# Mixing stage: 64x128 fp32 matmuls over pairs of heads replaced by 64x64 matmuls in four array quadrants, and the edges of table B copied

## What was changed

Each row h now has a matmul of its own, 64 stationary by 64 moving columns. The first row of a pair writes PSUM partitions 0 to 63, the second 64 to 127, so with the two halves of the contraction the matmuls go round four quadrants of the array. A chunk has 64 matmuls for 32. The result fills 256 columns of each bank for 512, so the evacuation takes two copies of 128x256 for four of 64x256, and the store two transfers for four. In the TensorE loop, the waits that depend on the loop's register come ahead of one small added matmul (64x128, two moving columns) whose result isn't used.

In table B the entries with i = 0 or j = 0 are entries of the factor tables; ScalarE copies them, and VectorE computes the inner 7x7 of each 8x8.

```diff
@@ SyncE
-            rows = x_dram.rearrange("(hh q m t) c (a j) -> q hh t (c a) m j", hh=2, q=NQ, t=2, j=64)
+            rows = x_dram.rearrange("(hh q m t) c (a j) -> q hh (t c a) m j", hh=2, q=NQ, t=2, j=64)
             with sp.Fori(0, NQ // 2) as it:
                 for s in range(2):
                     sp.wait_ge(evac, it * 2 + (s + 1))
                     for hh in range(2):
-                        for t in range(2):
-                            sp.dma_start(rows[it * 2 + s, hh, t], st[s][t * 64:(t + 1) * 64, hh, :, :]).then_inc(xd_out[s], 16)
+                        sp.dma_start(rows[it * 2 + s, hh], st[s][:, hh, :, :]).then_inc(xd_out[s], 16)
@@ ScalarE
+            def edge(q, s):
+
+                grid = bt[s][:].rearrange("p r h (i j) -> p (r h) i j", i=LE)
+                nc.scalar.activation(grid[:, :, 0, :], vtab[:, q].rearrange("p r (h j) -> p (r h) j", j=LE), ACT.Copy)
+                nc.scalar.activation(grid[:, :, 1:LE, 0], utab[:, q].rearrange("p r (h i) -> p (r h) i", i=LE)[:, :, 1:LE],
+                                     ACT.Copy).then_inc(edges, 1)
+
             def evacuate(n, s):
-                act.wait_ge(mixed, n + 1)
                 for hh in range(2):
-                    for t in range(2):
-                        rows = slice(t * 64, t * 64 + 64)
-                        src = banks[2 * s + hh][rows, :].rearrange("p (m t j) -> p m t j", t=2, j=64)[:, :, t, :]
-                        last = nc.scalar.activation(st[s][rows, hh, :, :], src, ACT.Copy)
+                    last = nc.scalar.activation(st[s][:, hh, :, :].rearrange("p m j -> p (m j)"),
+                                                banks[2 * s + hh][:, 0:4 * 64], ACT.Copy)
                 last.then_inc(evac, 1)
...
             with act.Fori(1, NQ // 2 - 1) as it:
                 for s in range(2):
                     act.wait_ge(b_ready, it * 2 + (s + 1))
                     act.wait_ge(g1_ready, it * 2 + (s + 1))
                     lefts(it * 2 + (s + 2), s)
-                    act.wait_ge(xd_out[s], it * 64)
+                    act.wait_ge(mixed, it * 2 + (s + 1))
+                    edge(it * 2 + (s + 2), s)
+                    act.wait_ge(xd_out[s], it * 32)
                     evacuate(it * 2 + s, s)
@@ VectorE
+            inner = [P, 2 * QH8, LE - 1, LE - 1]
+            tmp_grid = tmp[:, 0:2 * QH8 * (LE - 1) ** 2].rearrange("p (h i j) -> p h i j", i=LE - 1, j=LE - 1)
+
+            def inside(s):
+                return bt[s][:].rearrange("p r h (i j) -> p (r h) i j", i=LE)[:, :, 1:LE, 1:LE]
...
-                v.tensor_tensor(out, spread(0), row(vtab), ALU.mult)
+                v.tensor_tensor(inside(s), spread(0), row(vtab), ALU.mult)
...
-                v.tensor_tensor(tmp.rearrange("p (h i j) -> p h i j", i=LE, j=LE), spread(128), row(vrot),
-                                ALU.mult).then_inc(t2_done, 1)
+                v.tensor_tensor(tmp_grid, spread(128), row(vrot), ALU.mult).then_inc(t2_done, 1)
...
-                flat = bt[s][:].rearrange("p r h e -> p (r h e)")
-                v.tensor_tensor(flat, tmp, flat, ALU.add).then_inc(b_ready, 1)
+                v.tensor_tensor(inside(s), tmp_grid, inside(s), ALU.add).then_inc(b_ready, 1)
@@ TensorE
             def chunk(s):
                 for m in range(QH8 // 2):
-                    hs = slice(2 * m, 2 * m + 2)
-                    flat = lambda t, rows, r: t[rows, r, hs, :].rearrange("p h j -> p (h j)")
-                    halves = [(banks[2 * s + hh][:, m * P:(m + 1) * P], slice(hh * NS, (hh + 1) * NS)) for hh in range(2)]
                     for k, (g, r) in enumerate(((g1, 0), (g1, 1), (g2, 0), (g2, 1))):
-                        for dst, rows in halves:
-                            last = mmul(dst, flat(g[s], rows, r), flat(bt[s], rows, r), start=m == 0 and k == 0,
-                                        stop=m == QH8 // 2 - 1 and k == 3, skip_group_check=True)
+                        for t in range(2):
+                            for hh in range(2):
+                                rows = slice(hh * NS, (hh + 1) * NS)
+                                last = mmul(banks[2 * s + hh][t * 64:(t + 1) * 64, m * 64:(m + 1) * 64],
+                                            g[s][rows, r, 2 * m + t, :], bt[s][rows, r, 2 * m + t, :],
+                                            start=m == 0 and k == 0, stop=m == QH8 // 2 - 1 and k == 3,
+                                            skip_group_check=True)
                 last.then_inc(mixed, 1)
+
+            def lead(s):
+
+                pair = lambda t: t[s][0:NS, 0, 0:2, :].rearrange("p h e -> p (h e)")
+                mmul(banks[2 * s][:, 4 * P - 2:4 * P], pair(g1), pair(bt)[:, 0:2], start=True, stop=True, skip_group_check=True)
...
             with pe.Fori(1, NQ // 2) as it:
                 for s in range(2):
                     pe.wait_ge(b_ready, it * 2 + (s + 1))
+                    pe.wait_ge(edges, it * 2 + (s + 1))
                     pe.wait_ge(g1_ready, it * 2 + (s + 1))
                     pe.wait_ge(g2_ready, it * 2 + (s + 1))
                     pe.wait_ge(evac, it * 2 + (s - 1))
+                    lead(s)
                     chunk(s)
```

More of the change, by code:

```diff
@@ L317, in tower @@
         left_ready, t2_done = sem("left_ready"), sem("t2_done")
-        b_ready, g1_ready, g2_ready, mixed, evac, xd_out = (
-            sem("b_ready"), sem("g1_ready"), sem("g2_ready"), sem("mixed_ready"), sem("evacuated"),
+        b_ready, edges, g1_ready, g2_ready, mixed, evac, xd_out = (
+            sem("b_ready"), sem("b_edges"), sem("g1_ready"), sem("g2_ready"), sem("mixed_ready"), sem("evacuated"),
             [sem("xd_out0"), sem("xd_out1")])
@@ L389, in _ @@
                     for hh in range(2):
-                        for t in range(2):
-                            sp.dma_start(rows[it * 2 + s, hh, t], st[s][t * 64:(t + 1) * 64, hh, :, :]).then_inc(xd_out[s], 16)
+                        sp.dma_start(rows[it * 2 + s, hh], st[s][:, hh, :, :]).then_inc(xd_out[s], 16)
             for s in range(2):
-                sp.wait_ge(xd_out[s], 16 * 4 * (NQ // 2))
+                sp.wait_ge(xd_out[s], 16 * 2 * (NQ // 2))
             tokens_in = x_dram.rearrange("(t p) c d -> p t c d", t=TT)
@@ L601, in turn_p @@
                 nc.scalar.activation(pb[:, qs, 1, :], pa[:, qs, 0, :], ACT.Copy, scale=-1.0).then_inc(pb_done, 1)
+            def edge(q, s):
[3 more added lines that the diff above has]
+                                     ACT.Copy).then_inc(edges, 1)
             def evacuate(n, s):
-                act.wait_ge(mixed, n + 1)
                 for hh in range(2):
-                    for t in range(2):
-                        rows = slice(t * 64, t * 64 + 64)
-                        src = banks[2 * s + hh][rows, :].rearrange("p (m t j) -> p m t j", t=2, j=64)[:, :, t, :]
-                        last = nc.scalar.activation(st[s][rows, hh, :, :], src, ACT.Copy)
+                    last = nc.scalar.activation(st[s][:, hh, :, :].rearrange("p m j -> p (m j)"),
+                                                banks[2 * s + hh][:, 0:4 * 64], ACT.Copy)
                 last.then_inc(evac, 1)
             act.wait_ge(u_done, 1)
+            for s in range(2):
+                edge(s, s)
             act.wait_ge(mix_in, 16 * 6)
@@ L622, in _ @@
             for s in range(2):
+                act.wait_ge(mixed, s + 1)
+                edge(2 + s, s)
                 evacuate(s, s)
@@ L628, in _ @@
                     lefts(it * 2 + (s + 2), s)
-                    act.wait_ge(xd_out[s], it * 64)
+                    act.wait_ge(mixed, it * 2 + (s + 1))
+                    edge(it * 2 + (s + 2), s)
+                    act.wait_ge(xd_out[s], it * 32)
                     evacuate(it * 2 + s, s)
             for s in range(2):
-                act.wait_ge(xd_out[s], (NQ // 2 - 1) * 64)
+                act.wait_ge(mixed, NQ - 1 + s)
+                act.wait_ge(xd_out[s], (NQ // 2 - 1) * 32)
                 evacuate(NQ - 2 + s, s)
@@ L847, in _ @@
             times_mag(ptab, 2).then_inc(p_mag, 1)
+            inner = [P, 2 * QH8, LE - 1, LE - 1]
+            tmp_grid = tmp[:, 0:2 * QH8 * (LE - 1) ** 2].rearrange("p (h i j) -> p h i j", i=LE - 1, j=LE - 1)
+            def inside(s):
+                return bt[s][:].rearrange("p r h (i j) -> p (r h) i j", i=LE)[:, :, 1:LE, 1:LE]
             def grid_b(s, q, n):
-                out = bt[s][:].rearrange("p r h (i j) -> p (r h) i j", i=LE)
-                shape = [P, 2 * QH8, LE, LE]
                 def spread(col):
-                    return left[s][:, col:col + 128].rearrange("p (h i) -> p h i", i=LE).unsqueeze(3).to_broadcast(shape)
+                    return left[s][:, col:col + 128].rearrange("p (h i) -> p h i", i=LE)[:, :, 1:LE].unsqueeze(
+                        3).to_broadcast(inner)
                 def row(t):
-                    return t[:, q].rearrange("p r (h j) -> p (r h) j", j=LE).unsqueeze(2).to_broadcast(shape)
```

(18 more changed lines are left out.)

## The program it belongs to

```python
def _L0_tok_ref(C, log_dt, log_w_real, w_imag, L):   # H, N = 256, 64; L = 512
    dt = jnp.exp(log_dt)
    Cc = C[..., 0] + 1j * C[..., 1]                  # (8, H, N)
    w = -jnp.exp(log_w_real) + 1j * w_imag
    dtA = w * dt[:, None]                            # (H, N)
    K = dtA[:, :, None] * jnp.arange(L)
    Cm = Cc * (jnp.exp(dtA) - 1.0) / w
    K = jnp.einsum('chn,hnl->chl', Cm, jnp.exp(K))
    return 2 * K.real

h = _L0_tok_ref(x, L0_tok_log_dt, L0_tok_log_w_real, L0_tok_w_imag, 512)   # (8, 256, 512)
h = h + attention(layernorm(h))                      # 16 query heads, 4 key heads of 128
h = h + gated_update(layernorm(h))
```

## Baseline

| | |
|---|---|
| median of three runs | 862.8 us (862.48 to 863.54) |
| the profiled execution | 863.28 us, span 861.5 us |
| mean granted TensorE clock | 0.969 of full speed |
| busy share of the span | PE 89%, DVE 69%, ACT 53%, POOL 52% |
| chain that ended last | PE 77%, DVE 11%, POOL 6%, issue 3%, ACT 2%, DMA 1% |
| mixing matmuls on that chain (L1189) | 3% of the span |
| L1189, matmuls | 1024 records, 65.1 us busy |

### One profiled run, no edit

How to read it: one execution, slowest core, us unless ns; L and a number is a source line. 1 busy time by engine, 2 the same in 40 slices (tenths; PEclk the granted TensorE clock), 3 DMA queues, 4 the chain that set the end, 5 groups by cost and what they waited for, 6 DMA issues and landing times.

```text
span 861.5 us, 17620 instructions
## 1 busy us (share of the span) xinstructions
PE 766.9 (89%) x5880; PEld 706.6 (82%) x5880; DVE 594.4 (69%) x1618; ACT 457.3 (53%) x1243; POOL 449.8 (52%) x669
## 2 busy tenths in 40 slices
PE   0059975889999999999999999999999999999985
PEld 0058875779999999999999999999999998998762
DVE  7958983767776666566656565666565777777877
ACT  6324432656666565656656565655656555545421
POOL 0196761555454574644457474444565655656513
PEclk9999986889999999999999999999999999999996
DMA  9004335010001010200001020000010000000001
GB/s 201 0 1 70 62 63 220 25 37 2 0 0 37 1 51 2 74 0 0 0 1 50 1 75 0 0 0 0 2 49 2 1 2 25 24 24 24 1 25 73
DMA packets 31043, 26.43 MB, mean 31 GB/s; under 512 B 22988, under 2 KB 23372, under 8 KB 30740
## 3 DMA queue, kind: packets, MB, share of 16 engines
q1 hardware_dynamic: 30996, 25.84, 11.2%
HBM read 17.44 MB, written 8.39 MB: 30 GB/s over the span
## 4 chain that ended last, share of the span: by engine, by line
PE 77%; DVE 11%; POOL 6%; issue 3%; ACT 2%; DMA 1%; SPq 0%; DVEq 0%; POOLq 0%; ACTq 0%
PE bank L1176 17%; PE bank L1178 17%; PE bank L1177 17%; PE bank_pair L1176 4%; PE bank_pair L1178 4%; PE bank_pair L1177 4%; PE bank L1189 3%; POOL w_lo L422 2%; PE bank L1298 2%; PE bank_pair L1298 2%; PE bank_pair L1308 1%; PE bank L1308 1%; PE bank L1312 1%; PE bank L1252 1%; DVE bank_pair L864 1%
## 5 line engine op out<-in xcount | busy, mean ns | idle before, releaser
L1176 PE MATMUL bank<-xt_hi,w_hi 128*128 (+1 forms) x768 | 218.0, 284 | 2.3 <-DVE xt_lo L937 1.5
L1178 PE MATMUL bank<-xt_lo,w_hi 128*128 (+1 forms) x768 | 215.7, 281 | 0.0
L1177 PE MATMUL bank<-xt_hi,w_lo 128*128 (+1 forms) x768 | 215.6, 281 | 0.0
L945 DVE TENSOR_TENSOR kq<-bank,cst 128x512 f32<-128x512 f32 (+1 forms) x96 | 57.8, 603 | 143.6 <-ACT swap L659 107.3
L490 POOL TENSOR_TENSOR swap<-swap,cst 128x512 f32<-128x512 f32 (+1 forms) x96 | 105.7, 1103 | 84.4 <-ACT swap L659 80.5
L1176 PEld LDWEIGHTS bank<-xt_hi,w_hi 128*128 128x128 f32 x768 | 145.7, 190 | 3.3 <-issue 1.9
L1178 PEld LDWEIGHTS bank<-xt_lo,w_hi 128*128 128x128 f32 x768 | 145.5, 190 | 0.0
L1177 PEld LDWEIGHTS bank<-xt_hi,w_lo 128*128 128x128 f32 x768 | 145.4, 189 | 0.0
L347 POOL TENSOR_TENSOR spare<-cst 1x1 f32<-1x1 f32 x87 | 16.6, 191 | 230.8 <-DVE rinv L1079 141.2
L699 ACT ACTIVATE sm<-sm,mx 128x128 f32<-128x128 f32 (+1 forms) x256 | 113.6, 445 | 21.9 <-DVE mx L1069 21.8
L658 ACT ACTIVATE swap<-bank 64x512 f32<-64x512 f32 (+1 forms) x96 | 50.2, 523 | 127.8 <-PE bank L1178 125.1
(11 more groups left out here) (241 smaller groups left out, 1904.3 us busy)
## 6 DMA issues: line engine op xcount, KB each, us to landing
mixed<-st SPq DMA_DIRECT2D x64, 64.0 KB, 2.2
out<-x SPq DMA_DIRECT2D x16, 256.0 KB, 2.0
raw<-in_w_qkv SPq DMA_DIRECT2D x8, 384.0 KB, 3.7
raw<-in_w_o SPq DMA_DIRECT2D x10, 256.0 KB, 2.7
x<-mixed SPq DMA_DIRECT2D x2, 1280.0 KB, 10.9
norm_mem<-in_w_qkv SPq DMA_DIRECT2D x6, 384.0 KB, 3.8
x<-mixed SPq DMA_DIRECT2D x3, 512.0 KB, 4.5
norm_mem<-in_w_o SPq DMA_DIRECT2D x6, 256.0 KB, 2.8
```

The source lines that it names most:

```text
L945: v.tensor_tensor(view(kq), src, table(cosT), ALU.mult).then_inc(kq_cos, 1)
L1176: mmul(dst, lh, rh, start=start and k == 0, stop=False, skip_group_check=True)
L1177: mmul(dst, ll, rh, start=False, stop=False, skip_group_check=True)
L1178: last = mmul(dst, lh, rl, start=False, stop=stop and k == n - 1, skip_group_check=True)
```

## Forecast, written ahead of the run

The prediction took VectorE to set most of the mixing round, TensorE close behind. It summed 4.2 us from seven rounds and 1.6 us at the stage's end to -5.8 us, giving 857.0 us, range 848 to 872 us.

## On the chip

Faster: a run takes 1.9% less time than it did.

The changed kernel takes 847.0 us, the median of four runs (845.99 to 848.05); the kernel before took 863.2 us beside it. The ratio is 0.9812, with a 95% interval of 0.9800 to 0.9824.

The account below looks back on a forecast made before the run.

Parts of the forecast that it names:

- What bounds the loop before: Mixing loop, round of 8.29 us: VectorE sets most of it, waiting 0.23 us for TensorE, which is close behind.
- VectorE's saving: Table B in the mixing loop: three operations shrink from 1024 to 784 elements, 0.25 us each, 0.76 us a chunk.
- the VectorE limit of the prediction: Mixing loop: VectorE alone would need 8.06 - 1.52 = 6.5 us a round.
- TensorE's time: Mixing-loop chunk: record time goes with columns, about 29 ns; chunk near 3.7 us, 3.9 with the small matmul.
- Overlap of all four quadrants: Rival for mixing-loop matmuls: four quadrants truly overlap, VectorE's 6.5 us rules, kernel about 849 us; no separate chance given.
- The round from it: Mixing loop: VectorE 3.25, TensorE 3.9, handoffs 0.45 us; round taken as 7.7 us, saving 4.2 us over seven rounds.
- The end of the stage: Last tile's store: two transfers and two evacuations for four of each, 1.6 + 0.76 us, of which 1.6 us counted.
- The two feared costs: Strongest other side, mixing loop: issue floor or refetched loop body; round 14.6 us, kernel about 905 us; slower overall 0.30.
- issue floor near 57 ns: Rival for TensorE's loop: each weight load and matmul pair has this floor, so 128 records take 7.3 us a chunk.
- doubled loop body: Rival for TensorE's loop: the body must be fetched again each round; chunk 7.3 us, kernel about 905 us.
- floor of 35 ns a record: Middle case for TensorE's records in the mixing loop: such a floor would just cancel the gain; no separate chance given.

## Review

### Why the prediction was wrong in size

The main cause of the 16.1 us: TensorE's chunk of the mixing loop fell from 3.65 to 1.96 us because the four array quadrants work at the same time, and with VectorE's chunk shortened from 4.0 to 3.25 us by the copied edges a round of two chunks fell from 8.29 to 6.49 us. Seven rounds are 12.6 us; most of the rest, 2.8 us, is the shorter end of the stage. The two parts of the change need each other, as the kernels that lack one of them show. All but the first have the merged stores, and all but the first and the third the merged evacuations; the first and the third have no small matmul.

| kernel | TensorE's chunk, us | VectorE's chunk, us | round, us | sets the round | kernel, us |
|---|---|---|---|---|---|
| before | 3.65 | 4.0 | 8.29 | VectorE, 0.23 us a round on TensorE | 863.5 |
| changed, without the copied edges | 1.96 and 0.31 | 3.99 | 7.98 | VectorE | 859.0 |
| changed, with the 64x128 matmuls and the four evacuations of before | 3.65 | 3.25 | 7.56 | TensorE | 855.4 |
| changed, row halves in alternation, one column half after the other | 3.64 and 0.31 | 3.25 | 8.19 | TensorE | 860.4 (one run) |
| changed | 1.96 and 0.31 | 3.25 | 6.49 | VectorE | 847.0 |

- **What bounds the loop before: right.** The prediction read VectorE as the limit with TensorE close behind. With the copied edges taken out, the fast matmuls gained 0.3 us a round, as VectorE's wait of 0.23 us for TensorE had said.
- **VectorE's saving: right.** It was forecast as 0.25 us for each of three operations, from the times of 1024 and of 512 elements. Measured: 0.97 us for 784 elements against 1.22 for 1024, and 6.49 us a round where 6.5 was the VectorE limit of the prediction.
- **TensorE's time: the step that failed.** The prediction let a record's time go with its columns: 29 ns, so a chunk of 3.7 us, 3.9 with the small matmul. The chunk took 1.96 us, 15.3 ns a record. Overlap of all four quadrants stood in the prediction only as a rival case, priced at about 849 us, and that is the case that came. The single records show what was missed. Before, two records start 12 ns apart, and the next two follow 112 ns after the first. In the changed kernel four start 6 to 7 ns apart, and the next four follow after 58 ns. So the time of a group did go with its columns, and the group grew from two records to four, which the prediction left out. The order of the loops decides it: the column half and the row half are the two innermost loops, so four neighbouring matmuls never share a quadrant. With the same matmuls ordered so that only the row halves alternate, two records start 7 ns apart every 58 ns, a record takes 28.4 ns, and the kernel took 860.4 us. Ordered one quadrant after the other a record takes 99.5 ns, and the kernel took 1001.0 us. The Trainium skill, in "TensorEngine Tiling (Array Packing)", section "Key Properties", says that different tiles can execute weight loads and matmuls in parallel; the trace agrees, with 99.5, 28.4 and 15.3 ns a record for one, two and four quadrants.
- **The round from it: mis-sized by 1.2 us.** 7.7 us were forecast and 6.49 measured; over seven rounds that is 8.5 us. Even for the assumed record time the round was too short. With only the row halves in alternation it is 8.19 us. There the small matmul stands between the chunks and takes 0.31 us, where 0.2 was assumed. The kernel with the 64x128 matmuls takes as long for a chunk (3.65 us) but has no small matmul, and its round is 7.56 us, 0.6 less. So the forecast of 857.0 us held neither of the two cases.
- **The end of the stage: right in kind, too small.** The prediction counted 1.6 us for two transfers less and left the evacuations out. From the last evacuation's start to the load of the tokens the time fell from 6.29 to 3.45 us, 2.8 us. The evacuations gave 1.55 - 0.67 = 0.9 of it. The rest is the stores: from the last evacuation's end to the load 4.74 us, now 2.78. The kernel with the four copies of before and the two transfers of the change shows the same split: 1.55 us for the copies and 2.78 us from there to the load. A copy of 128x256 (385 ns) costs what one of 64x256 did (378 ns), so two fewer are pure gain where they end the stage.
- **The two feared costs did not come.** No issue floor near 57 ns showed: the records are 15.3 ns apart on average. The Trainium skill, in "TensorEngine Tiling (Array Packing)", section "Instruction Overhead", says that a matmul has about 60 cycles of overhead. At 2.4 GHz that would be 25 ns (an estimate from that section of the Trainium skill). The trace does not show that as a limit of the pace when four quadrants alternate. Nor did the doubled loop body add anything that a round shows: TensorE's 128 records still follow each other in 1.96 us, and VectorE runs through all rounds without a pause. The prediction's floor of 35 ns a record that "would just cancel the gain" doesn't follow from its own terms: 128 records of 35 ns and the small matmul are 4.7 us a chunk and 9.4 us a round, about 6 us slower in all; the gain is cancelled near 32 ns.
- **The small matmul cost nothing here.** It takes 0.31 us in front of a chunk, but TensorE stands idle 0.9 to 1.05 us before it anyway. Where TensorE sets the round, with only the row halves in alternation, it is on the path.

With the measured terms the sum comes close to the median: the forecast of 857.0 less 8.5 us for the rounds and 1.2 us for the end of the stage is 847.3 us, against 847.0. Against the two profiled executions, 17.3 us apart, the terms (12.6 and 2.8 us) leave about 1.9 us. From the loop's start to the last evacuation the traces gain 13.1 us, 0.5 more than seven rounds of 1.8. The first round isn't like the others. TensorE's first chunk in the loop took 5.36 us before, while the granted clock rose from 0.50 (64 to 66 us) to 1.00 (68 to 70 us). In the changed kernel it took 3.67 us, its records about 29 ns apart, at a clock of 0.50 throughout. The attention stage gains 1.5 us, of which 0.7 lie in its first projection, where the clock came back earlier relative to the work: 1.00 from 128.2 to 130.2 us, against 0.68 from 144 to 146 us, the same stretch of the work before. Why it came back earlier, and where the other 0.8 us come from, was not tried apart and stays open.

### What to carry to other kernels

When two engines hand tables to each other and both are near the limit, price each alone and both together: here the two halves of the change shortened a round by 0.3 and 0.7 us alone and by 1.8 us together. Small matmuls that use half of the array's rows and half of its columns are paid by how they alternate over the quadrants, not only by their columns, so read the innermost loops before costing them. And where four quadrants work at once, look for the next engine: GpSimd is now busy 30.07 of 32.44 us in these rounds, 6.0 of 6.49 us a round, so a still shorter VectorE chunk could gain at most about 0.5 us a round (an estimate from these two numbers).

### What the hardware showed that was not expected

The same 128 records of 64x64 took 12.7 us with neighbours in one quadrant, 3.64 us with two row halves in alternation, and 1.96 us with all four quadrants: 99.5, 28.4 and 15.3 ns a record. From one quadrant to two the gain is 3.5 times, more than two quadrants at once can explain. Within one quadrant the records start 106 to 107 ns apart. That spacing stays the same where the results go to another place of the bank, which they do after every eight records, so it isn't the repeated adding to one place that makes them slow. The Trainium skill, in "TensorE: Matmul & The Clock Gate", section "The mechanism", has a weight load overlap matmuls in flight only when the row group differs; the step from 99.5 to 28.4 ns, where the row half alternates, agrees with that, but no run here separates the weight loads from the matmuls, and with the row half the result bank alternates too. An order in which only the column halves alternate was not run. The step from two to four, at the same alternation of rows and banks, is 1.86 times.

With the edges not copied, TensorE was busy about 6 of 10 us, and its granted clock fell in mid-loop. The stretches of 2 us (columns as in the windows above):

```profile
94.00:96.00 2.00, 0.65 (x46) 0.52 (x36) 2.00 (x3) 0.66 (x2) 1.11 (x1) 1.00 0.00 0
96.00:98.00 2.00, 1.68 (x62) 1.67 (x66) 2.00 (x3) 0.53 (x2) 1.87 (x2) 0.74 0.63 131
98.00:100.00 2.00, 2.00 (x80) 1.89 (x72) 2.00 (x3) 0.00 (x0) 0.00 (x0) 0.50 0.00 0
100.00:102.00 2.00, 1.84 (x100) 1.75 (x100) 1.85 (x3) 1.08 (x4) 1.71 (x1) 0.91 0.02 4
```

It went from 1.00 (2.4 GHz) to 0.50 (1.2 GHz) and back to 0.91 after a stretch in which TensorE was busy throughout. One chunk took 3.26 us instead of 1.96, and VectorE lost no more than 0.15 us by it (busy 1.85 of the last 2 us), since TensorE had waited 1.5 to 1.7 us for table B before each chunk. In the changed kernel the clock stayed at 0.99 over the five rounds, with TensorE busy 24.45 of 32.44 us.
